# A fused attention and mixture kernel: reordered slots and prologue, and output projections that give token rows directly

## The chip, the cores and the metric

The kernel runs on one core of one Trainium2 chip. The metric is the device time of one execution in microseconds; three runs of the kernel before took 592.08, 593.14 and 593.7 us, median 593.14.

The engines are TensorE (PE; its weight loads are listed apart as PEld), VectorE (DVE), ScalarE (ACT), GpSimd (POOL) and SyncE (SP), which issues most transfers. Each runs its own list of instructions in order and they meet at semaphores.

## The reference

Everything is float32. 32 images of 36 patches become tokens, get a class token and 32 text tokens, and go through one attention and one mixture layer:

```
tok = patches @ W + b                       # (32, 36, 256), patches have 768 values
h = layernorm([cls, tok] + pos) * gamma + beta
h = concat([h, txt])                        # 69 rows of 256 per image
h = h + softmax(q k^T / 8 + bias) v @ Wo    # q, k, v of layernorm(h), 16 heads of 64
logits = layernorm(h) @ gate_w              # 8 experts, the best two kept
s = silu(x @ Wu[e]) * (x @ Wv[e])           # x = layernorm(h), 64 wide for each expert
out = h + sum over the two experts of weight * (s @ Wo[e])
```

## The kernel before

**Groups, bodies, slots.** The images are worked in 8 groups of 4 (276 token rows, COLS). Almost all dense products are held transposed, with features on partitions and the 276 rows as columns. A precise product is made of three matmuls (`three`, L373): each operand is split in a high part (`_hi`, rounded) and a low part (`_lo`, the rest), and hi x hi, hi x lo and lo x hi are added up in PSUM. The weights come in 17 pieces through a staging buffer of two places; ScalarE casts a piece to its high part and VectorE subtracts to get the low part (`piece`, L532 and L663; the places in the order of work in `split_at`, L253).

The program is a software pipeline: bodies b = -1 to 9, each of 8 slots n. In body b attention works on group b, one head pair m = 8b + n per slot, while the front (patch tokens, layernorm, transposes) works on group b + 1 and the back (Wo's second half, layernorm, gate, experts) on group b - 1. In each slot TensorE does: scores of pair m + 2, context of pair m, the jobs of the list `first`, the transposed probabilities of pair m + 1, the jobs of the list `second` (L509 to L528). `slot_jobs` (L53) writes both lists out by hand. Before the change `first` begins with vback (a transpose of v) and vT, and `second` with q and k of pair m + 3.

Each job writes one of three PSUM banks psD in turn (`Job`, L93), and must find the bank evacuated by the engine that empties the job three before it (`taken`). The evacuations stand in each engine's own order: ScalarE L610 to L656, VectorE L846 to L916, GpSimd L951 to L987.

**Softmax.** After scores, VectorE adds the bias (L858) and takes the maximum (L863), GpSimd subtracts it (L967), ScalarE takes exp (L643), VectorE sums (L894) and inverts (L896), GpSimd multiplies (L982), and TensorE transposes the result one slot later (L491).

**Wo and Wdown.** `woa` (pairs 0 to 3, slots 5 and 6) and `wob` (pairs 4 to 7, slot 0 of the next body) multiply with Wo stationary (128 x 128) and the context moving (276 columns), one job per half of the 256 outputs (L420). The result is transposed: ScalarE copies woa to `wo_part` (L565), VectorE adds wob to it (L686), and the job `aback` in slot 1 transposes the sum back to 92 token rows on partitions (3 tiles of 92, L429 to L435), from where VectorE adds it to the residual `h_res` (L693). `down` (slot 7) does the same for the experts' output: ScalarE copies (L567), `yback` in slot 0 of the next body transposes, VectorE adds the residual into y (L695), SP stores.

**Prologue.** ScalarE's queue issues ten loads of constants, gamma and beta among them, each broadcast to 128 partitions (L599). SP loads patches, half of Wtok, two weight pieces and text, stores the relative-position table and reads it back skewed as the bias, stores the token rows, and then goes on with piece 2 and the following ones (L322 to L341). In body -1 the patch tokens are made in slot 1, their statistics in slot 2, the affine step in slot 3, the transposes xf in slot 5; weight pieces 0 and 1 are split in slot 2, piece 2 in slot 4.

Of the kernel before, what the change touches and what calls it, by code (L numbers as in the profile page):

```python
# [13 lines left out]
P = 128  # L14
# [6 lines left out]
D = 256  # L21
# [21 lines left out]
BANKS = 3  # L43
REP = -(-(P + NPATCH - 1) // NPATCH)
# [8 lines left out]
def slot_jobs(b, n):  # L53
# [4 lines left out]
    first = pair_job("vback", m + 1) + pair_job("vT", m + 2)  # L58
    second = qk
    tok = [("tok", t, 0) for t in ([0, 1] if b < 0 else [b + 2]) if t < XTILES]  # L60
    if n == 0:
        first += [("yback", k - 1, 0), ("yback", k - 1, 1), ("wob", k, 0)]
        second = qk + [("wob", k, 1)]
    elif n == 1:
        first += [("aback", k, 0), ("aback", k, 1)]
        second = qk + tok
    elif n == 2:
        second = qk + [("xb", k, 0), ("xb", k, 1)]
    elif n == 3:
        first += [("logit", k, 0), ("u", k, 0), ("v", k, 0)]  # L70
        second = qk + [("u", k, 1), ("v", k, 1)]
    elif n == 4:
        first += [("u", k, 2), ("v", k, 2)]
        second = qk + [("u", k, 3), ("v", k, 3)]
    elif n == 5:
        first += [("xf", f, 0), ("xf", f, 1), ("woa", a, 0)]
    elif n == 6:
        first += [("wT", k, 0), ("woa", a, 1)]
        second = qk + [("mix", k, i) for i in range(FT)]
    else:  # L80
        second = qk + [("down", k, 0), ("down", k, 1)]
# [4 lines left out]
BODIES = range(-1, GROUPS + 2)  # L86
# [38 lines left out]
RUNS_UPTO = [sum(len(r) for r in RUNS[:t + 1]) for t in range(XTILES)]  # L125


def build(nc, xp, txt, wtok, btok, cls, pos, gamma, beta, wqkv, wo, table, gatew, wup, wdown, onehot, h0, skewed, out):
    with ExitStack() as ctx:
# [9 lines left out]
        def pair_of(name, shape):  # L139
# [14 lines left out]
        gammab = sb("gammab", [P, D])  # L154
        betab = sb("betab", [P, D])
# [46 lines left out]
        select_f = act_f[0:E, :, 0:P]  # L202
# [7 lines left out]
        tok_consts, affine_consts, table_consts, gate_const, wtok_loaded = map(  # L210
            sem, ("tok_consts", "affine_consts", "table_consts", "gate_const", "wtok_loaded"))
# [8 lines left out]
        piece_loaded = [sem(f"piece_loaded{i}") for i in range(2)]  # L220
# [13 lines left out]
        tok_gamma, tok_final, tok_stored, txt_copied, text_loaded, stored = map(  # L234
            sem, ("tok_gamma", "tok_final", "tok_stored", "txt_copied", "text_loaded", "stored"))
# [8 lines left out]
        def part(w, *index):  # L244
# [8 lines left out]
        split_at = {(-1, 2): [0, 1], (-1, 4): [2], (-1, 5): [3], (-1, 6): [4], (-1, 7): [5],  # L253
                    **{(0, n): [6 + n] for n in range(SLOTS)}, (1, 0): [14], (1, 1): [15], (1, 2): [16]}

        def staged(i):
            shape = pieces[i][1].shape
            v = stage[:, i % 2, 0:int(np.prod(shape[1:]))]
# [20 lines left out]
        def _(sp):  # L279
            def load_piece(i):  # L280
                if i >= 2:
                    sp.wait_ge(piece_split, i - 1)
                sp.dma_start(staged(i), pieces[i][0]).then_inc(piece_loaded[i % 2], 16)
# [5 lines left out]
            def store_tok(t):  # L289
                sp.wait_ge(tok_final, t + 1)  # L290
                for img, images_, row, at, count in RUNS[t]:
                    sp.dma_start(h0[img:img + images_, row:row + count, :].rearrange("b s e -> (b s) e") if images_ == 1
                                 else h0[img:img + images_, row:row + count, :],
                                 tokx[t % 2][at:at + images_ * count, :]).then_inc(tok_stored, 16)
# [8 lines left out]
            def load_res(g):  # L303
                sp.wait_ge(tok_stored, 16 * RUNS_UPTO[g + 1])
# [5 lines left out]
                if g >= 2:  # L310
                    for i in range(2):
                        job = Job("yback", g - 2, i)
# [3 lines left out]
            def store_out(g):  # L316
                for i in range(2):
                    job = Job("yback", g, i)
# [6 lines left out]
            load_piece(0)  # L325
            load_text(0)
            load_piece(1)
# [8 lines left out]
            store_tok(1)  # L336
            copy_txt(0)
            load_x(2)
            load_text(1)
            for i in range(2, 6):  # L340
                load_piece(i)  # L341
            for b in range(0, GROUPS + 2):
                if 0 <= b - 2:
                    store_out(b - 2)
                if b < GROUPS:
# [692 lines left out]
```

## Time and profile before

| what | us |
|---|---|
| median of three runs | 593.14 |
| the profiled execution | 593.4 |
| its span, first to last instruction | 591.7 |
| TensorE busy | 524.8 (89%) |
| VectorE busy | 346.3 (59%) |
| ScalarE busy | 297.2 (50%) |
| GpSimd busy | 219.2 (37%) |
| first scores start | 38.2 |

Times in rows are microseconds from the span's start, unless marked ns. Ends of matmuls are modelled, and matmuls overlap, so a step is read from start to start. "Idle before" is the idle time of the engine ahead of an instruction, and the name behind an arrow is what released it. "Issue" is time in which the engine waited for nothing that the profile shows. The granted clock is given as a share of TensorE's full speed.

### The profile page before, as it was taken

What the parts mean: (1) busy time and instruction counts of PE and PEld (TensorE: products, weight loads), DVE (VectorE), ACT (ScalarE), POOL (GpSimd) and SP (SyncE); (2) the same over time, 40 slices, a digit from 0 to 9 for tenths busy, and PEclk for the clock granted to TensorE, in tenths of its full rate; (3) what the DMA queues carried; (4) which work ended last, traced back from release to release, by engine and by line L of the source; (5) the groups of instructions that cost most, each with busy time, mean ns of one, the idle gap of its engine ahead of it and who ended that gap; (6) DMA issues with size and microseconds to landing.
All of it is one profiled execution on the core that took longest, in us unless ns stands there. A gap on an engine that the chain in (4) does not pass through costs nothing.

```text
span 591.7 us, 13697 instructions
## 1 busy us (share of the span) xinstructions
PE 524.8 (89%) x5434; PEld 486.5 (82%) x5434; DVE 346.3 (59%) x798; ACT 297.2 (50%) x704; POOL 219.2 (37%) x232
## 2 busy tenths in 40 slices
PE   4258988999999999999999999999999999999574
PEld 3257878988898998999898889998898889898574
DVE  2536574778536854577546854577456754666331
ACT  1236656465545655366635554465535554655121
POOL 2205343435243434334433524244423434345022
PEclk9659989999999999999999998999899999999877
DMA  8332222110001000110011000200010000100000
GB/s 231 100 107 84 82 61 65 38 31 17 1 15 62 20 1 1 49 37 11 1 32 46 20 1 2 63 22 12 1 36 14 11 1 6 35 2 3 19 0 20
DMA packets 14101, 20.11 MB, mean 34 GB/s; under 512 B 2305, under 2 KB 10422, under 8 KB 14006
## 3 DMA queue, kind: packets, MB, share of 16 engines
q1 hardware_dynamic: 13219, 18.44, 10.7%
q10 hardware_dynamic: 818, 0.79, 0.5%
q8 instruction: 44, 0.72, 0.5%
q14 instruction: 20, 0.16, 0.1%
HBM read 15.15 MB, written 5.13 MB: 34 GB/s over the span
## 4 chain that ended last, share of the span: by engine, by line
PE 77%; DVE 9%; issue 5%; POOL 3%; ACT 3%; DMA 2%; DVEq 0%; ACTq 0%; SPq 0%
PE psD L374 15%; PE psD L375 14%; PE psD L376 14%; PE psS L483 7%; PE psC L503 6%; PE psD L419 6%; PE psT L491 5%; PE psD L394 4%; POOL sT_lo L978 2%; PE psD L435 2%; DVE xn_text L750 1%; PE psD L395 1%; DVE sm L894 1%; DVE prob L858 1%; DVE above L819 1%
## 5 line engine op out<-in xcount | busy, mean ns | idle before, releaser
L982 POOL TENSOR_TENSOR prob<-prob,rc 69x552 f32<-69x552 f32 x64 | 73.7, 1152 | 177.1 <-DVE rc L896 177.0
L374 PE MATMUL psD<-XT_hi,Wqkv_hi 128*128 128x276 f32 x384 | 125.8, 328 | 12.4 <-DVE XT_lo L661 6.8
L967 POOL TENSOR_TENSOR prob<-prob,mx 69x552 f32<-69x552 f32 x64 | 72.1, 1126 | 113.7 <-DVE mx L863 113.7
L375 PE MATMUL psD<-XT_lo,Wqkv_hi 128*128 128x276 f32 x384 | 113.4, 295 | 0.0
L376 PE MATMUL psD<-XT_hi,Wqkv_lo 128*128 128x276 f32 x384 | 112.7, 293 | 0.0
L894 DVE TENSOR_REDUCE sm<-prob 69x8 f32<-69x552 f32 x64 | 46.3, 723 | 101.5 <-ACT prob L643 101.0
L374 PEld LDWEIGHTS psD<-XT_hi,Wqkv_hi 128*128 128x128 f32 x384 | 74.9, 195 | 14.4 <-issue 7.2
L375 PEld LDWEIGHTS psD<-XT_lo,Wqkv_hi 128*128 128x128 f32 x384 | 75.1, 195 | 0.0
L376 PEld LDWEIGHTS psD<-XT_hi,Wqkv_lo 128*128 128x128 f32 x384 | 74.6, 194 | 0.0
L858 DVE TENSOR_TENSOR prob<-psS,bias 69x552 f32<-69x552 f32 x64 | 46.5, 727 | 37.6 <-PE psS L483 36.7
L483 PE MATMUL psS<-K,Q 64*69 64x69 f32 x1024 | 48.9, 231 | 15.8 <-issue 15.8
L483 PEld LDWEIGHTS psS<-K,Q 64*69 64x69 f32 x1024 | 40.3, 140 | 26.0 <-issue 23.7
L623 ACT CAST ctxT_hi<-psC 128x276 fp32r<-128x276 f32 x64 | 24.8, 388 | 65.5 <-PE psC L503 65.4
L633 ACT COPY PT<-psT 69x552 f32<-69x552 f32 x64 | 39.2, 612 | 26.1 <-PE psT L491 22.4
L863 DVE TENSOR_REDUCE mx<-prob 69x8 f32<-69x552 f32 x64 | 46.3, 724 | 2.2
L503 PE MATMUL psC<-PT,V 69*64 69x69 f32 x1024 | 45.7, 231 | 0.8 <-ACT PT L633 0.8
L561 ACT COPY V<-psD 69x512 f32<-69x512 f32 x64 | 37.2, 582 | 13.6 <-PE psD L419 13.6
L643 ACT ACTIVATE prob<-prob 69x552 f32<-69x552 f32 x64 | 42.6, 665 | 2.5 <-POOL prob L967 2.5
L491 PE MATMUL psT<-ident,prob 69*69 69x69 f32 x512 | 43.4, 229 | 0.0
L419 PE MATMUL psD<-ident,vT 128*69 128x128 f32 x256 | 43.1, 292 | 0.0
L491 PEld LDWEIGHTS psT<-ident,prob 69*69 69x69 f32 x512 | 41.9, 145 | 0.3 <-POOL prob L982 0.3
L503 PEld LDWEIGHTS psC<-PT,V 69*64 69x64 f32 x1024 | 36.5, 137 | 5.6 <-issue 1.1
(151 smaller groups left out, 1170.5 us busy)
## 6 DMA issues: line engine op xcount, KB each, us to landing
xt<-xp SPq DMA_DIRECT2D x9, 384.0 KB, 3.3
stage<-wqkv SPq DMA_DIRECT2D x8, 384.0 KB, 4.2
out<-act_f SPq DMA_DIRECT2D x8, 276.0 KB
h_res<-h SPq DMA_DIRECT2D x4, 276.0 KB
xt<-h SPq DMA_DIRECT2D x4, 276.0 KB
text<-txt SPq DMA_DIRECT2D x8, 128.0 KB, 2.1
h<-txt SPq DMA_DIRECT2D x8, 128.0 KB
stage<-wup SPq DMA_DIRECT2D x4, 256.0 KB, 2.7
```

The source lines that it names most:

```text
L374: pe.matmul(out_ap, w[0], x[0], start=first, stop=False)
L375: pe.matmul(out_ap, w[0], x[1], start=False, stop=False)
L376: return pe.matmul(out_ap, w[1], x[0], start=False, stop=last)
L419: mm = pe.transpose(ps[0:S, P * b:P * b + P], vT[:, S * b:S * b + S], ident[:, :])
L483: mm = pe.matmul(psS[0:S, h, at], Q[m % 2][r, at], K[m % 2][r, at], start=True, stop=True)
L491: mm = pe.transpose(psT[0:S, h, S * b:S * b + S], prob[m % 2][:, GB * h + b, :], ident[0:S, 0:S])
L503: mm = pe.matmul(psC[r, 0, at], V[m % 2][:, b, r], PT[:, h, at], start=True, stop=True)
L858: dve.tensor_tensor(prob[m % 2][:].rearrange("p (h b) k -> p h b k", h=2), psS[0:S, :, 0:COLS].rearrange("p h (b k) -> p h b k", b=GB), bi ...
L863: dve.tensor_reduce(mx[m % 2][:], prob[m % 2][:], AX.X, ALU.max).then_inc(max_ready, 1)
L894: dve.tensor_reduce(sm[m % 2][:], prob[m % 2][:], AX.X, ALU.add).then_inc(sum_ready, 1)
L967: pool.tensor_tensor(pr[:], pr[:], mx[m % 2][:].unsqueeze(2).to_broadcast((S, 2 * GB, S)), ALU.subtract).then_inc(shifted, 1)
L982: pool.tensor_tensor(pr[:], pr[:], rc[m % 2][:].unsqueeze(2).to_broadcast((S, 2 * GB, S)), ALU.mult).then_inc(probs_ready, 1)
```

## The change

1. **Order in the slots.** q and k of pair m + 3 go to `first`, vback and vT to `second` (in slot 5 vback and vT stay first). woa1 moves from slot 6 to slot 5. ScalarE evacuates q and k ahead of the copy PT, and in four slots takes exp between the jobs of `first`. VectorE does token statistics and affine in slot 2 between the maximum and the sum, top-2 and the text's normalisation behind the jobs of `first`, and the back's statistics behind the reciprocal. GpSimd makes the first two low parts of slot 7 ahead of the softmax subtraction.
2. **Rows directly.** woa, wob and down hold 92 token rows of the context (or of s) stationary and move the 256 columns of Wo (or Wdown), so that PSUM gets token rows. Job 0 makes row tiles 0 and 1, job 1 tile 2. VectorE adds them to h_res, and down's into y. The jobs aback and yback, wo_part's copies and the last body go.
3. **Prologue.** gamma and beta come as one row each and are spread by a matmul with ones (affine_row); 20 transposes of ident into a free bank run first on TensorE and 36 more behind the patch jobs (`keep_clock`). The staging buffer has a third place (in act_f), so piece 2 loads at the start; casts and low parts of pieces have places of their own (hi_at, lo_at). Piece 3 is loaded ahead of the copies of the next group. The counter tok_stored is split in two.

```
 def slot_jobs(b, n):
...
+    v = pair_job("vback", m + 1) + pair_job("vT", m + 2)
...
+    first, second = {
+        0: (qk + [("wob", k, 0)], [("wob", k, 1)] + v),
+        1: (qk, tok + v),
+        2: (qk, v + [("xb", k, 0), ("xb", k, 1)]),
+        3: (qk + [("logit", k, 0), ("u", k, 0), ("v", k, 0)], [("u", k, 1), ("v", k, 1)] + v),
+        4: (qk + [("u", k, 2), ("v", k, 2)], [("u", k, 3), ("v", k, 3)] + v),
+        5: (v + [("xf", f, 0), ("xf", f, 1), ("woa", a, 0)] + qk, [("woa", a, 1)]),
+        6: (qk + [("wT", k, 0)], v + [("mix", k, i) for i in range(FT)]),
+        7: (qk, v + [("down", k, 0), ("down", k, 1)]),
+    }[n]
...
-BODIES = range(-1, GROUPS + 2)
+BODIES = range(-1, GROUPS + 1)
...
+        later = {**{(0, n): [6 + n] for n in range(SLOTS)}, (1, 0): [14], (1, 1): [15], (1, 2): [16]}
+        hi_at = {(-1, 1): [0], (-1, 2): [1, 2], (-1, 5): [3], (-1, 6): [4], (-1, 7): [5], **later}
+        lo_at = {(-1, 4): [0], (-1, 5): [1, 2], (-1, 6): [3, 4], (-1, 7): [5], **later}
...
+            buffer = act_f[:].rearrange("p t c -> p (t c)") if i % STAGES == 2 else stage[:, i % STAGES, :]
...
             load_text(0)
-            load_piece(1)
+            for i in range(3):
+                load_piece(i)
...
             store_tok(1)
+            load_piece(3)
             copy_txt(0)
...
-                    for p in range(first, first + HALF):
-                        if i == 0:
-                            pe.wait_ge(ctx_lo, g * PAIRS + p + 1)
-                        mm = three(ps[:, 0:COLS], [w[:, p, P * i:P * i + P] for w in Wo],
-                                   [c[:, p, :] for c in ctxT], p == first, p == first + HALF - 1)
...
                     for t in ((0, 1), (2,))[i]:
+                        rows, at = slice(RT * t, RT * t + RT), D * (t % 2)
+                        for p in range(first, first + HALF):
+                            if t == 0:
+                                pe.wait_ge(ctx_lo, g * PAIRS + p + 1)
+                            hi, lo = (c[:, p, rows] for c in ctxT)
+                            pe.matmul(ps[0:RT, at:at + D], hi, Wo[0][:, p, :], start=(p == first), stop=False)
+                            pe.matmul(ps[0:RT, at:at + D], hi, Wo[1][:, p, :], start=False, stop=False)
+                            mm = pe.matmul(ps[0:RT, at:at + D], lo, Wo[0][:, p, :], start=False, stop=(p == first + HALF - 1))
...
+            def keep_clock(count):
+                for _ in range(count):
+                    pe.transpose(psS[:, 1, 0:P], ident[:, :], ident[:, :])
+            pe.wait_ge(masks_made, 1)
+            keep_clock(20)
...
+            act.dma_start(Wtok[:, 0:3, :], wtok[:, 0:3, :]).then_inc(wtok_loaded, 16)
+            for dst, src, landed in ((affine_row[:, 0, :], gamma.unsqueeze(0), affine_consts),
+                                     (affine_row[:, 1, :], beta.unsqueeze(0), affine_consts),
+                                     (cls32, cls[0].partition_broadcast(BATCH), cls_consts),
+                                     (pos32, pos[0].partition_broadcast(BATCH), cls_consts),
+                                     (onehot_sb, onehot, table_consts), (table_sb, table, table_consts),
+                                     (posb[0:NPATCH, :], pos[1:NTOK, :], tok_consts),
+                                     (posb[NPATCH:PK, :], btok.unsqueeze(0), tok_consts), (gate_f[:], gatew, gate_const)):
                 act.dma_start(dst, src).then_inc(landed, 16)
...
-                    for j in first:
+                    early = [j for j in first if j[0] in ("q", "k") and n != 5]
+                    for j in early:
...
+                    for j in first[len(early):]:
+                        dense(*j)
+                        if waiting and (j[0], j[2]) in (("wob", 0), ("u", 0), ("u", 2), ("xf", 1)):
+                            exp(m + 2)
+                            waiting = False
...
-                    if kind == "aback":
+                    if kind == "woa":
                         dve.wait_ge(res_loaded[g % 2], 16 * (g // 2 + 1))
...
+                    dve.tensor_tensor(y[:, tiles, :] if kind == "down" else res, rows, res, ALU.add).then_inc(free, 1)
```

## Rows read from the trace of the kernel before

**Rows 1.** The page: busy time by engine, and the granted clock in 40 slices.

```profile
PE 524.8 (89%) x5434; PEld 486.5 (82%) x5434; DVE 346.3 (59%) x798; ACT 297.2 (50%) x704; POOL 219.2 (37%) x232
...
PEclk9659989999999999999999998999899999999877
```

**Rows 2.** Engines by stretch: length; busy us (x instructions) per engine, clock, DMA share, GB/s.

```profile
0.00:26.20 26.20, 9.92 (x32) 6.80 (x32) 10.44 (x34) 5.33 (x10) 6.50 (x18) 0.87 0.58 156
...
26.20:38.20 12.00, 4.64 (x19) 3.98 (x19) 1.78 (x5) 2.40 (x8) 0.00 (x0) 0.50 0.47 154
...
38.20:102.90 64.70, 56.58 (x622) 52.43 (x622) 39.49 (x73) 39.50 (x85) 26.51 (x21) 0.93 0.25 75
...
281.90:347.40 65.50, 62.76 (x678) 58.36 (x679) 41.02 (x96) 35.18 (x85) 26.20 (x27) 1.00 0.08 22
...
544.90:591.70 46.80, 29.23 (x169) 27.25 (x167) 14.09 (x42) 9.54 (x25) 9.36 (x13) 0.76 0.04 13
```

**Rows 3.** TensorE groups by shape: busy us, mean ns | idle before.

```profile
L374 PE MATMUL psD<-ctxT_hi,Wo_hi 128*128 128x276 f32 x128 | 39.1, 306 | 0.0
...
L374 PE MATMUL psD<-XB_S,Wdown_hi 128*128 128x276 f32 x64 | 21.6, 337 | 1.5 <-POOL sT_lo L978 0.8
...
L435 PE MATMUL psD<-ident,aT 128*92 128x128 f32 x96 | 13.1, 272 | 1.8 <-ACT aT L567 1.1 <-DVE aT L686 0.6
```

**Rows 4.** TensorE in order of time, 301 to 326 us: start, length.

```profile
301.59 0.81 PE L435 MATMUL psD<-ident,aT 128*92 128x128 f32 x6
...
302.46 0.29 PE L375 MATMUL psD<-ctxT_lo,Wo_hi 128*128 128x276 f32 x1
...
303.74 0.29 PE L376 MATMUL psD<-ctxT_hi,Wo_lo 128*128 128x276 f32 x1
...
312.86 2.75 PE L394 MATMUL psD<-Wtok,xt 128*128 128x256 f32 x12
...
315.54 0.48 PE L395 MATMUL psD<-posb,where 37*128 37x256 f32 x1
...
324.51 0.23 PE L444 MATMUL psD<-Wgate,XB_S 128*92 128x16 f32 x1
...
325.16 0.23 PE L444 MATMUL psD<-Wgate,XB_S 128*92 128x16 f32 x1
```

**Rows 5.** Waits: engine, line, releaser: us in total, times, longest.

```profile
PE psS L483 <- issue: 15.8, 24, 1.7
...
PE psD L374 <- DVE act_f L702: 5.1, 6, 1.0
```

**Rows 6.** All engines in order of time, one slot of the ramp.

```profile
50.75 0.96 DVE L661 TENSOR_TENSOR Wqkv_lo<-stage,Wqkv_hi 128x768 fp32r<-128x768 f32 x1
...
53.19 1.11 POOL L967 TENSOR_TENSOR prob<-prob,mx 69x552 f32<-69x552 f32 x1 [0.51 <-DVE mx L863]
...
55.28 0.72 DVE L894 TENSOR_REDUCE sm<-prob 69x8 f32<-69x552 f32 x1 [1.82 <-ACT prob L643]
```

**Rows 7.** The chain of waits up to 35 us: start, length, what.

```profile
8.26 5.01 PE psD L394 x12
...
18.61 1.73 DVE Wqkv_lo L661 x2
...
26.57 5.07 DMA stage<-wqkv
...
31.67 0.84 ACT Wqkv_hi L534
...
33.49 0.84 DVE XT_lo L661 x4
```

**Rows 8.** The chain of waits from 583 us on.

```profile
583.91 0.40 ACT aT L567
...
584.44 0.62 PE psD L435 x4
...
585.09 0.69 DVE act_f L695
```

More of the change, by code:

```diff
@@ L43 @@
 BANKS = 3
+STAGES = 3
 REP = -(-(P + NPATCH - 1) // NPATCH)
@@ L682, in dense @@
                     lo_part(XB[1][:, i, :], ps[:, 0:COLS], XB[0][:, i, :]).then_inc(free, 1)
-                elif kind == "wob":
-                    first = Job("woa", g, i)
-                    dve.wait_ge(taken[first.bank], first.before + 1)
-                    dve.tensor_tensor(aT[:, i, :], ps[:, 0:COLS], wo_part[:, i, :], ALU.add).then_inc(free, 1)
-                elif kind in ("aback", "yback"):
+                elif kind in ("woa", "wob", "down"):
                     tiles = slice(0, 2) if i == 0 else slice(2, TILES)
@@ L690, in dense @@
                     res = h_res[g % 2][:, tiles, :]
[L691 removed]
+                    if kind == "woa":
                         dve.wait_ge(res_loaded[g % 2], 16 * (g // 2 + 1))
[L693 to L695 removed]
+                    if kind == "wob":
+                        first = Job("woa", g, i)
+                        dve.wait_ge(taken[first.bank], first.before + 1)
+                    dve.tensor_tensor(y[:, tiles, :] if kind == "down" else res, rows, res, ALU.add).then_inc(free, 1)
                 elif kind == "logit":
@@ L865, in _ @@
                         shift_of("back", b - 1)
-                    if front and n == 3:
-                        for t in tiles:
-                            tok_affine(t)
                     if front and n == 4:
@@ L875, in _ @@
                         normalise_back(b - 1)
+                    if front and n == 2:
+                        for t in tiles:
+                            tok_stats(t)
+                    for j in first:
+                        dense(*j)
+                    if front and n == 2:
+                        for t in tiles:
+                            tok_affine(t)
+                    if back and n == 3:
+                        top2_compare(b - 1)
                     if front and n == 4:
@@ L896, in _ @@
                         dve.reciprocal(rc[m % 2][:], sm[m % 2][:]).then_inc(recip_ready, 1)
+                    if back and n == 1:
+                        back_stats(b - 1)
                     for j in second:
                         dense(*j)
-                    if front and n == 2:
-                        for t in tiles:
-                            tok_stats(t)
                     if back and n == 3:
@@ L955, in _ @@
                     m = PAIRS * b + n
-                    if n == 3:
+                    if front and n == 4:
+                        power("front", b + 1)
+                    if back and n == 7:
+                        for t in range(2):
+                            low_part(b - 1, t)
+                    if alive(m + 2):
+                        pool.wait_ge(max_ready, m + 3)
+                        pr = prob[m % 2]
+                        pool.tensor_tensor(pr[:], pr[:], mx[m % 2][:].unsqueeze(2).to_broadcast((S, 2 * GB, S)),
+                                           ALU.subtract).then_inc(shifted, 1)
+                    if n == 2:
                         for t in tiles:
```

209 lines of the change are left out of this document (84 added, 125 removed).

## The prediction, made before the change was run

> **What bounds it now.** I read the page first, then engines by stretch. TensorE is busy 89% of the span and the next engine, VectorE, 59% [rows 1]. The stretches say more [rows 2]. In one body of the steady part, 281.9 to 347.4 us, TensorE is busy 62.8 of 65.5 us at the full clock (1.00, 2.4 GHz), VectorE 41.0, ScalarE 35.2: TensorE alone sets the end there, and each microsecond given to it is lost. Three other stretches are not like that: up to 26.2 us TensorE works 9.9 us, from 26.2 to 38.2 it works 4.6 of 12 at the half clock (0.50, 1.2 GHz), and the tail after 544.9 us has 29.2 busy in 46.8. The ramp between 38.2 and 102.9 leaves 8 us of 64.7 idle. So the change is three questions: what TensorE has to do per group, which waits inside a body go, and how much of the 38 us before the first scores goes.
>
> **TensorE's work per group.** Now Wo takes 48 matmuls and Wdown 24: the group counts are 128 and 64 for one of three lines over 8 groups [rows 3]. Each moves 276 columns; ten steps between 302.46 and 303.74 make 0.128 us each [rows 4], so 72 x 0.128 = 9.2 us. The 12 transposes of aback and yback (96 over 8 groups [rows 3]) go: from the start of six at 301.59 to the second Wo matmul at 302.46 are 0.87 us [rows 4], of which the first Wo matmul has an estimated 0.22, so 0.65 for six and 1.3 for twelve. After: for each of 3 row tiles 8 x 3 matmuls for Wo and 4 x 3 for Wdown, 108 in all, with 256 moving and 92 stationary columns. No row shows that shape. Column rate: the patch matmuls put 12 of 256 columns, in two passes each, into 312.86 to 315.54 us, 0.22 each [rows 4], so one pass of 256 is at least 0.109. Weight side: eight gate matmuls, with the same 92 stationary columns and hardly any moving ones, take from 324.51 to 325.16 [rows 4], 0.08 each: loading 92 columns would not hold back 0.109. Upper end: 0.128, if the rate of now is a cost per matmul that neither count changes. I take 0.110, because 276 columns at the column rate would be 0.118 and 0.128 therefore looks like the 128-column load, which shrinks. 108 x 0.110 = 11.9, minus 10.5: **+1.4 us per group** (ends +1.3 and +3.3).
>
> The Trainium skill speaks against the change more than my sum does ("TensorE: Matmul & The Clock Gate", section "Back-to-back issue gap"): a warm step lasts N / 2.4 ns plus 2.5. For 276 columns that gives 0.118, where the trace has 0.128; by the page the old work would be 9.7, the new 11.8, +2.0 per group, and the total 588.
>
> **Waits inside a body.** Scores wait 24 times, 15.8 us, for "issue" [rows 5]: in the code this is the evacuation of k, the last job of the slot, which ScalarE does after exp, while the scores that need it come next on TensorE. With q and k first in the slot, other jobs lie between. By their places in the timeline two of them lie in each body (slots 2 and 5), sixteen of the 24, at about 0.55 each: 1.1 us per body gone. The other eight are in the ramp. In slot 4 a bank waits for VectorE's u evacuation, 5.1 us in 6 cases [rows 5], 0.85 each; u now stands ahead of the text normalisation and the top-2 ranking in VectorE's order, so I take it out. New waits: vT becomes the job that needs the bank of u3 (slot 4) or u1 (slot 3), whose evacuation stands behind the sum and reciprocal on VectorE; a row half of Wo fills a bank for 24 matmuls, 2.6 us, before VectorE may add it, and VectorE's sum of the softmax queues behind that wait. No row shows these; nothing at one end, and 2 us per body at the other (two waits as long as the longest 1.0 of the u row [rows 5]). I take 0.6, near the low end, because the sum has a slot of slack: its probabilities are needed half a slot later. Body: 1.4 - 1.1 - 0.85 + 0.6 = 0. **Seven bodies: 0.** ScalarE loses four copies per group, VectorE trades two adds for longer ones; neither bounds a body [rows 2], so nothing. Woa now reads the residual in slot 5 of its own body, not in the next one: the load is issued before slot 0, so five slots cover it; uncovered it would cost a transfer like the 5.07 of [rows 7], once. On GpSimd two low parts go ahead of the softmax subtraction in slot 7; exp, sum and the transposes queue behind it, covered by the same slack; without it about 1.5 us per body, two parts no longer than the 1.11 of the subtraction [rows 6].
>
> **Prologue.** The chain [rows 7] goes: patch matmuls at the half clock (8.26, 5.01 us), splitting of two weight pieces on VectorE ahead of the token affine (1.73), then the load of piece 2 (26.57, 5.07 us), which ScalarE's cast waits for in front of the casts of XT (31.67), VectorE's XT_lo ending at 34.33. After:
> - A third buffer lets piece 2 load at the start, and its cast runs slots earlier. From 26.2 remain six transposes, 2 x 0.81 at the half clock [rows 4], casts of 544 columns, under the 0.84 of the 768-column cast, and 0.84 of XT_lo [rows 7]: 29.5 instead of 34.3, -4.8 us.
> - Weight splitting moves behind: -1.7.
> - Twenty transposes run before the loads land, so the patch matmuls may meet the full clock: 5.01 against 2.68 for the same 12 [rows 4, 7], -2.3.
> - The two broadcasts of 128 rows become two rows, a matmul and a copy, off the patch path; but posb and btok are now the last of ScalarE's queue but one, four issues later: +0.5 (0 to 2).
> - On SP's queue the third piece goes ahead of the bias store, and piece 3 ahead of a text copy, a patch load and a text load; they wait on work that ends before 26 us, so nothing.
>
> **Prologue: -8.3 us** (ends -4 and -11).
>
> **Ramp.** One loop sets the slot there [rows 6]: VectorE's low part of a weight piece (50.75), add and max, GpSimd's subtraction (53.19), exp, the sum at 55.28; from the low part to the next sum 4.5 us, then the reciprocal and again a piece: 5.5 per slot. Taking k's evacuation away doesn't open it, and a piece's cast now comes after the evacuations of vback and vT. I credit nothing of the eight ramp waits. **0** (-6 to +4).
>
> **Tail.** A hand-off (copy at 583.91, transposes, add at 585.09) lasts 1.2 us [rows 8]; three go after the last scores (two Wdown, one Wo), 3.6, and the first add (0.69) hides behind the second part's matmuls twice, 1.2. The added work is 11.9 - 9.2 = 2.7. **-2.1.** The dropped last body had only yback.
>
> Sum: -8.3 + 0 + 0 - 2.1 = -10.4, on the profiled execution's 593.4 us (span 591.7), which is 0.26 above the median of the three runs: **583 us**.
>
> **Rivals.**
> 1. *Row matmuls keep the 0.128 step* (slower). Place: Wo and Wdown in every group. Price 108 x 0.018 x 8 = 15.5 us: 598.5. It decides from 0.122 us on, where 108 x 8 x 0.012 eats the 10.4. For it: the 0.128 is explained by no row; against: the gate's 0.08 step. 0.12.
> 2. *Banks and VectorE's order take the place of the removed waits*: 2 us per body instead of 0.6, 7 x 1.4 = 9.8: 593, no change. For it: only three banks, as the u row shows; against: earlier exp. 0.12.
> 3. *More waits go than I credit*: no new waits (-4.2) and most of the eight ramp waits (15.8 / 24 x 8 = 5.3): 573. For it: 8 us idle in the ramp [rows 2]; against: the loop of rows 6. 0.20.
> 4. *The transposes don't do what they are placed for*: the patch matmuls start at the half clock, which stood at 0.50 after 26.2 us too, though a few transposes ran [rows 2]: +2.3, 585.5. The Trainium skill has this as a rule (same page, "Part 4: PE-mode transpose"): a transpose does not bring on the full clock. No run here shows it yet. 0.10.
>
> My forecast has 0.46. Forecast, 3 and 4 are faster: 0.76; 2 is the same, 0.12 (a difference under 0.3%, some 1.8 us, can't be told from none here); 1 is slower, 0.12. The range runs from below rival 3, 570, to rival 2, 593; rival 1 and a rest below 570 stay out.
>
> **What would show it.** Steps between row matmuls of 0.11 us; the first scores near 30 us instead of 38.2; patch matmuls of 2.7 us; no "issue" wait ahead of scores in the bodies; a body of 65 to 66 us. Wrong if the step is 0.128, if a body exceeds 67 us through waits for taken banks, or if the first scores come after 35 us.

## The result, and the profile after

The changed kernel takes **596.01 us** (median of 6 runs, 594.35 to 596.96), the kernel before, beside it on the same chip, 593.42 (592.08 to 594.69): a ratio of 1.0042, 95% interval 1.0022 to 1.0063. It is slower by 2.6 us, where 583 us, 10 us less, was forecast. The profiled execution took 596.96 us, the longest of the six; its span is 595.1. A ratio leaves out executions over 1.5% above the fastest of their kernel, while a median takes all in, so in what follows a ratio need not be the quotient of the medians.

The page of the kernel after: busy time, and the granted clock in 40 slices.

```profile
PE 554.7 (93%) x5684; PEld 512.8 (86%) x5684; DVE 329.6 (55%) x798; ACT 286.4 (48%) x673; POOL 215.8 (36%) x233
...
PEclk8889989999899999999899999999999999999877
```

Against [rows 1] every other engine has less to do and TensorE has 29.9 us more, 10.3 of it ahead of the first scores (24.9 against 14.6), where the added transposes run. Engines by stretch, after (length; busy us and instructions of PE, PEld, DVE, ACT, POOL; clock; DMA):

```profile
0.00:10.40 10.40, 5.55 (x22) 4.42 (x22) 0.00 (x0) 2.38 (x3) 2.79 (x14) 1.00 0.82 287
10.40:34.70 24.30, 19.33 (x88) 15.06 (x88) 12.33 (x39) 6.06 (x16) 3.38 (x5) 0.72 0.51 109
34.70:98.00 63.30, 56.72 (x632) 52.35 (x633) 41.55 (x74) 36.82 (x79) 24.02 (x21) 0.95 0.27 82
98.00:166.80 68.80, 66.38 (x704) 61.76 (x703) 42.31 (x101) 37.57 (x89) 27.93 (x29) 0.98 0.05 15
232.20:299.10 66.90, 66.17 (x704) 61.78 (x703) 38.21 (x95) 33.81 (x81) 26.10 (x27) 0.97 0.08 22
299.10:364.50 65.40, 64.67 (x704) 60.27 (x703) 38.22 (x95) 33.81 (x81) 26.14 (x27) 1.00 0.08 22
496.80:595.10 98.30, 80.32 (x739) 74.79 (x738) 42.42 (x109) 34.50 (x82) 27.06 (x30) 0.87 0.04 13
```

Of these, 299.1 to 364.5 answers to the body of [rows 2]: 65.4 us against 65.5, TensorE now busy in all but 0.7 of it. The body ahead of it has the same instructions and takes 1.5 us longer, with a clock of 0.97 instead of 1.00. The rest, by the same marks (first scores, scores of slot 10, of slot 18, of slot 58, end):

| stretch | before | after | difference | forecast |
|---|---|---|---|---|
| to the scores of slot 10 | 102.9 | 98.0 | -4.9 | -8.3 |
| (of it to the first scores) | 38.2 | 34.7 | -3.5 | -8.3 |
| first full body | 65.5 | 68.8 | +3.3 | 0 |
| five bodies more | 328.4 | 330.0 | +1.6 | 0 |
| rest | 94.9 | 98.3 | +3.4 | -2.1 |

The row matmuls are new. TensorE in order of time, after, in one Wo job of a steady body at full clock:

```profile
347.31 0.28 PE L428 MATMUL psD<-Wo_lo,ctxT_hi 128*92 128x256 f32 x1
347.43 0.28 PE L429 MATMUL psD<-Wo_hi,ctxT_lo 128*92 128x256 f32 x1
...
348.49 0.28 PE L429 MATMUL psD<-Wo_hi,ctxT_lo 128*92 128x256 f32 x1
```

Ten steps from 347.31 to 348.49 are 0.118 us each (0.117 as the mean over the five steady bodies), where [rows 4] had 0.128 for 276 columns and the forecast 0.110. The waits of TensorE before, in the five bodies from 168.4 to 496.8 us (total, times, longest):

```profile
PE psS L483 <- issue: 5.1, 10, 0.6
PE psD L374 <- DVE act_f L702: 4.3, 5, 1.0
PE psD L462 <- DVE act_f L707: 2.6, 5, 0.5
```

And after, from 232 to 497 us, four bodies:

```profile
PE psD L401 <- ACT V L574: 2.3, 4, 0.6
```

Both views are whole. In the bodies both waits of [rows 5] are gone, and with them a third, of the mix jobs (L462), 0.5 us a body. One is new: the transposes xb (L401) wait 0.6 us a body behind ScalarE's evacuation of V. The chain up to 35 us, after (start, length, what), against [rows 7]:

```profile
3.39 7.11 DMA wo_part<-table
...
10.55 0.63 PE psC L518 x2
...
11.34 5.46 PE psD L391 x12
...
26.00 0.87 POOL rs_front L936
...
28.23 1.56 PE psD L397 x6
...
34.67 0.73 PE psS L481 x16
```

The DMA of piece 2 and the weight splitting, 6.8 us of [rows 7], are gone; but the patch matmuls start 3.1 us later than before and still run at half clock. TensorE stood behind the bias table's matmul, whose two loads are now late in ScalarE's queue and landed at 10.50. This execution is an extreme: in the nine other traces of kernels with this prologue (from the runs below) the table's matmul starts at 8.9 to 9.9 us instead of 10.55, the patch matmuls at 10.0 to 10.3, the first scores come at 31.6 to 32.4 and those of slot 10 at 94.0 to 96.9.

The chain of the tail after (L456 is mix, L467 the row Wdown), against [rows 8]:

```profile
580.50 0.46 DVE act_f L721
...
581.48 0.78 POOL sT_lo L946
...
582.40 0.49 PE psD L467
...
589.01 0.13 PE psD L469
589.16 0.42 DVE act_f L709
```

No copy and transposes stand between Wdown and VectorE's add any more; 36 row matmuls do, most of them at half clock (0.21 us a step until 587.2).

Slot 7 in the two bodies above, after, shows where the extra 1.5 us lie:

```profile
288.60:299.10 10.50, 10.50 (x101) 10.18 (x100) 3.98 (x8) 4.13 (x10) 5.50 (x7) 0.84 0.01 2
355.50:364.50 9.00, 9.00 (x101) 8.65 (x100) 4.01 (x8) 4.16 (x10) 5.56 (x7) 1.00 0.00 0
```

The same 101 matmuls, TensorE busy in all of both, and the clock at its lower level for 3.4 us (from 290.3) of the first. In the bodies such falls come at 157.1, 290.3 and 488.2 us, in the kernel before at 357.4 and 422.3, each time in slot 7, at most 1.9 us behind the start of its scores, which follow the mix jobs. Two more of 3.4 us, at 519.0 and 549.7, lie in the rest (before: one, at 545.2). The prediction has no word on this.

### The profile page after: what moved, and what is told of

It reads as the page before. It is cut to its first block, busy times and chain, and to the rows that moved or that the text cites. A ratio compares the mean times of both kernels' runs of the same rounds, so it can differ in the third digit from the quotient of the medians.

```text
span 595.1 us, 14139 instructions
## 1 busy us (share of the span) xinstructions
PE 554.7 (93%) x5684; PEld 512.8 (86%) x5684; DVE 329.6 (55%) x798; ACT 286.4 (48%) x673; POOL 215.8 (36%) x233
## 4 chain that ended last, share of the span: by engine, by line
PE 79%; ACT 7%; DVE 6%; issue 3%; POOL 2%; DMA 1%; ACTq 0%; DVEq 0%
PE psD L371 12%; PE psD L372 10%; PE psD L373 10%; PE psC L503 6%; PE psS L481 6%; PE psT L491 5%; PE psD L391 4%; PE psD L427 4%; PE psD L416 4%; PE psD L429 4%; PE psD L428 4%; PE psD L467 2%; PE psD L468 2%; PE psD L469 2%; ACT prob L609 2%
## 5 line engine op out<-in xcount | busy, mean ns | idle before, releaser
L999 POOL TENSOR_TENSOR prob<-prob,rc 69x552 f32<-69x552 f32 x64 | 72.3, 1130 | 174.3 <-DVE rc L910 174.3
L982 POOL TENSOR_TENSOR prob<-prob,mx 69x552 f32<-69x552 f32 x64 | 70.8, 1107 | 131.5 <-DVE mx L878 131.5
L373 PEld LDWEIGHTS psD<-XT_hi,Wqkv_lo 128*128 128x128 f32 x384 | 75.8, 197 | 0.0
L637 ACT CAST ctxT_hi<-psC 128x276 fp32r<-128x276 f32 x64 | 24.9, 389 | 77.9 <-PE psC L503 77.9
L427 PE MATMUL psD<-Wo_hi,ctxT_hi 128*92 128x256 f32 x192 | 55.1, 287 | 0.0
L428 PE MATMUL psD<-Wo_lo,ctxT_hi 128*92 128x256 f32 x192 | 53.7, 280 | 0.0
L429 PE MATMUL psD<-Wo_hi,ctxT_lo 128*92 128x256 f32 x192 | 53.7, 280 | 0.0
L568 ACT COPY Q<-psD 128x276 f32<-128x276 f32 x64 | 25.0, 390 | 53.7 <-PE psD L373 53.7
L609 ACT ACTIVATE prob<-prob 69x552 f32<-69x552 f32 x64 | 42.5, 664 | 10.6 <-POOL prob L982 10.4
L481 PE MATMUL psS<-K,Q 64*69 64x69 f32 x1024 | 46.1, 229 | 0.5 <-issue 0.5
L503 PEld LDWEIGHTS psC<-PT,V 69*64 69x64 f32 x1024 | 36.9, 139 | 10.6 <-ACT V L574 6.1
```

Of the source, the lines that this page charges most:

```text
L373: return pe.matmul(out_ap, w[1], x[0], start=False, stop=last)
L427: pe.matmul(ps[0:RT, at:at + D], hi, Wo[0][:, p, :], start=(p == first), stop=False)
L428: pe.matmul(ps[0:RT, at:at + D], hi, Wo[1][:, p, :], start=False, stop=False)
L429: mm = pe.matmul(ps[0:RT, at:at + D], lo, Wo[0][:, p, :], start=False, stop=(p == first + HALF - 1))
L481: mm = pe.matmul(psS[0:S, h, at], Q[m % 2][r, at], K[m % 2][r, at], start=True, stop=True)
L503: mm = pe.matmul(psC[r, 0, at], V[m % 2][:, b, r], PT[:, h, at], start=True, stop=True)
```

## Experiments

The theory to begin with: TensorE sets the end, the row projections cost it more than forecast, the new order and prologue give about as much back, and the clock takes the rest. The rival: a row step costs what was forecast, and new waits ate the gain.

**The two halves apart.** The kernel before with the row projections alone (Wo here, Wdown in the same way):

```diff
-mm = three(ps[:, 0:COLS], [w[:, p, P * i:P * i + P] for w in Wo],
-           [c[:, p, :] for c in ctxT], p == first, p == first + HALF - 1)
+pe.matmul(ps[0:RT, at:at + D], hi, Wo[0][:, p, :], start=(p == first), stop=False)
+pe.matmul(ps[0:RT, at:at + D], hi, Wo[1][:, p, :], start=False, stop=False)
+mm = pe.matmul(ps[0:RT, at:at + D], lo, Wo[0][:, p, :], start=False, stop=(p == first + HALF - 1))
...
```

> The kernel before, its order and prologue kept, with the row projections alone (woa, wob and down give token rows; aback, yback and the copies go). Theory A, TensorE's time sets the end and the rows cost it more: 108 matmuls at the 0.117 us that the changed kernel shows are 12.6 us against 10.5 for 72 at 0.128 and 12 transposes, +2.1 us in each of 8 groups, some 3 us back in the tail: about 607 us. Rival B, the rows are free because copies, transposes and hand-offs go with them, and the new order or the prologue is what costs: 593 us or less.

Measured: 608.53 us, ratio 1.0252 (1.0205 to 1.0299). A. The five steady bodies take 68.1 us against 65.3, each with a fall of the clock in slot 7.

The change with the transposed projections put back, so order and prologue alone:

```diff
-        0: (qk + [("wob", k, 0)], [("wob", k, 1)] + v),
-        1: (qk, tok + v),
+        0: (qk + [("yback", k - 1, 0), ("yback", k - 1, 1), ("wob", k, 0)], [("wob", k, 1)] + v),
+        1: (qk + [("aback", k, 0), ("aback", k, 1)], tok + v),
...
```

> The changed kernel, its order and prologue kept, with the transposed projections of before put back (aback in slot 1, yback in slot 0 behind q and k, the last body back). Theory A: 2.1 us per group less, some 3 more in the tail: about 582 us, a body of 63.3 us between the same scores. Rival B: 596 us or more, since the order is what costs.

Measured: 586.88 us, ratio 0.9877 (0.9838 to 0.9915). A in its sign, 5 us short of its size: bodies of 64.9, and again a fall in each of the five steady ones. So the rows cost and the order gives, but 14.4 and -7.3 make +7.1, not 2.6. The falls differ from kernel to kernel, and they had to be taken out to see the two halves.

**What sets the row step.** 72 of the 108 row matmuls per group with 128 stationary columns:

```diff
-rows, at = slice(RT * t, RT * t + RT), D * (t % 2)
+wide = P if t < 2 else RT
+rows, at = slice(RT * t, RT * t + wide), D * (t % 2)
...
-pe.matmul(ps[0:RT, at:at + D], hi, Wo[0][:, p, :], start=(p == first), stop=False)
+pe.matmul(ps[0:wide, at:at + D], hi, Wo[0][:, p, :], start=(p == first), stop=False)
...
```

> The changed kernel, but the row matmuls of the first two of three row tiles (72 of 108 per group) take 128 stationary columns instead of 92, the other 36 rows of the result being read by nobody. Count and moving columns stay. Theory A (the prediction's: the step is set by the load of the stationary columns): those 72 steps go from 0.117 towards 0.127, 0.72 us per group, total 596.3 + 5.8 = 602. Theory B (the step goes by the moving columns, 0.127 / 276 = 0.46 ns each and 0.117 / 256 = 0.46): all steps stay 0.117, total 596 to 597.

Measured: 596.74 us, ratio 1.0060 (1.0036 to 1.0085): B. TensorE in order of time in this run, one Wdown job:

```profile
359.42 0.28 PE L470 MATMUL psD<-Wdown_lo,XB_S 128*128 128x256 f32 x1
...
360.60 0.28 PE L471 MATMUL psD<-Wdown_hi,sT_lo 128*128 128x256 f32 x1
```

Ten steps in 1.18 us, 0.118 with 128 stationary columns as with 92. The load of the stationary columns does not set the step; 0.128 / 276 and 0.118 / 256 are both 0.46 ns per moving column (two points that lie so near can't tell a rate per column from a fixed part in each step).

**The prologue.** The change without its 20 and 36 transposes:

```diff
-            keep_clock(20)
...
-                    if (b, n) == (-1, 1):
-                        keep_clock(36)
```

> The changed kernel without the 20 and the 36 transposes that are to hold the clock. If they do nothing for the patch matmuls (which took 5.5 us with them): 595 to 597 us, patch matmuls 5 us again. If they hold the clock for the second patch tile and the first projections: 598 to 600 us, the second tile's 12 matmuls above 4 us instead of 2.9.

Measured: 596.91 us, ratio 1.0048 (1.0029 to 1.0067): as with them. The patch matmuls took 4.69 us without the transposes and 5.46 with them. The clock by stretch in the kernel after shows how:

```profile
6.95:10.37 3.42, 1.21 (x3) 0.29 (x2) 0.00 (x0) 1.09 (x2) 0.00 (x0) 1.00 1.01 359
10.37:17.19 6.82, 6.48 (x15) 4.42 (x16) 3.33 (x11) 0.00 (x0) 1.22 (x2) 0.50 0.52 65
```

The transposes ran from 2.60 to 7.10 us, 0.22 us each where a steady body has 0.11 (0.65 for six), so at the half clock, and the full clock came at 6.95 (the 1.00 of the stretch up to 10.4 us in the result is that of its end). TensorE then waited for the table and was busy 1.2 of 3.4 us; at 10.37 the clock fell, and at 11.34 the patch matmuls began. Not every execution does this. Of the eleven traces with the 20 transposes the clock rose at 6.7 to 7.2 us in seven, and fell again at 10.1 to 10.6 in all of them; in the other four it first rose at 14.8 to 15.0. The 12 patch matmuls took 4.3 to 5.5 us in the eleven and 4.2 to 5.4 in the six traces without the transposes, never the 2.7 of the forecast.

The change with ScalarE's loads in the order of before (the two of the table and the two of posb ahead of the others), and the table matmul first again:

```diff
+pe.wait_ge(table_consts, 16 * 2)
+pe.matmul(psC[0:HEADS, 0, 0:NREL], table_sb, onehot_sb, start=True, stop=True).then_inc(rel_done, 1)
 pe.wait_ge(ones_ready, 1)
 pe.wait_ge(affine_consts, 32)
...
-pe.wait_ge(table_consts, 16 * 2)
-pe.matmul(psC[0:HEADS, 0, 0:NREL], table_sb, onehot_sb, start=True, stop=True).then_inc(rel_done, 1)
...
```

> The changed kernel with ScalarE's loads in the order of before (table, pos and btok ahead of gamma, beta and the class token) and the table matmul ahead of the spreading matmul. If the late table (TensorE waits for it until 10.6 us) is what takes the prologue's gain: patch matmuls start near 8.4 us instead of 11.3, first scores near 32 instead of 34.7, total 593 us. If the start of the ramp is set by weight pieces or the softmax loop: first scores earlier, but the scores of pair 10 at 98 us as now and the total 596 us.

Measured: 594.96 us, ratio 1.0018 (0.9995 to 1.0041). The patch matmuls start at 9.39 us and the first scores come at 31.5 instead of 34.7; and in the profiled run the 3.2 us last to the end (span 591.9). But 34.7 is the late execution described above: against the 31.6 to 32.4 of the nine other traces the new order of the loads gains little or nothing there. By the ratios the whole is 1.4 us faster than the change (1.0018 against 1.0042), with intervals that overlap. Both of these edits together, on the order alone:

> Order and prologue of the change with the transposed projections of the kernel before, the constants of the prologue loaded and used in the order of the kernel before, and no clock transposes. Theory A (the late constants cost the first scores 3.2 us, as the run with the constants alone showed, and nothing takes it back): the 586.9 of the same kernel without this edit, minus 3.2, 583.5. Rival B (the ramp waits for the weight pieces, so an earlier start is given back there, as most of it was with the row projections): 586 to 587, with the first scores near 30 us but the second body starting where it did, at 94.7.

Measured: 589.45 us, ratio 0.9891 (0.9844 to 0.9938): neither. First scores at 34.3 us, 2.0 later than in the kernel it was made from, with the clock at half for 10.2 us from 23.5. The patch matmuls start at 11.0 instead of 10.1, since TensorE now waits until 9.0 for gamma and beta, whose spreading matmul stands ahead of them. The 3.2 us that theory A took came from the one late execution. Which executions meet which clock in the prologue is not settled here.

**What makes the clock fall.** Three edits of the order alone, each meant to part the mix jobs from the small matmuls or to fill them. First mix early:

```diff
-        6: (qk + [("wT", k, 0)], v + [("mix", k, i) for i in range(FT)]),
+        6: (qk + [("wT", k, 0)], pair_job("vback", m + 1) + [("mix", k, i) for i in range(FT)]
+            + pair_job("vT", m + 2)),
```

> Order and prologue of the change with the transposed projections, and in slot 6 the four mix jobs go ahead of the vT job instead of behind it, so that six 276-column matmuls of vT stand between the mix jobs and the small score matmuls of slot 7. No work is added or left out. Theory A (TensorE's clock falls in slot 7 because mix, which waits for banks, and the small score and context matmuls lie back to back): the seven falls of 3.4 us at half clock in the seven bodies go, each about 1.6 us: bodies 63.3 instead of 64.9, total 586.9 - 7 x 1.6 = 575.7. Rival B (the falls hang on the whole load of the body, not on the neighbours of the mix jobs): falls stay, at 586 to 588, or move to another slot. Rival C (mix, nearer to its operands, waits for them): bodies 65.5 to 66, total 591 to 594.

Measured: 598.27 us, ratio 1.0049 (1.0022 to 1.0077). A is refuted; nearest is C, for another reason: mix waits, but mostly for its banks (behind V and act_f, 3.9 us in five bodies), not for its operands. And the falls are longer, 6.8 to 10.2 us in four bodies of six; the two bodies without one take 64.3 and 64.4. The same edit on the changed kernel:

> The changed kernel with the four mix jobs of slot 6 ahead of vT. Theory A (the clock falls in slot 7 are caused by mix, scores and context lying together): the four to five falls in the bodies and the tail go, 1.5 us each: 596.3 - 6 to 7.5 = 589 to 590, bodies 65.3 without exception. Rival B (falls do not depend on the neighbours): 596. Rival C (mix waits for its operands): 600 or more.

Measured: 615.75 us, ratio 1.0253 (1.0160 to 1.0346). C's time here too; the bodies of the profiled execution (607.02 us) with falls are 69.3 to 69.7 us, those with none 66.3 and 66.4.

Mix longer:

```diff
-pe.matmul(ps[:, 0:COLS], select[:, i, :], wT[0][:, :], start=True, stop=False)
-mm = pe.matmul(ps[:, 0:COLS], select[:, i, :], wT[1][:, :], start=False, stop=True)
+for _ in range(4 if i == FT - 1 else 1):
+    pe.matmul(ps[:, 0:COLS], select[:, i, :], wT[0][:, :], start=True, stop=False)
+    mm = pe.matmul(ps[:, 0:COLS], select[:, i, :], wT[1][:, :], start=False, stop=True)
```

> Order and prologue of the change with the transposed projections; the two matmuls of the last mix job are made four times over (each time started anew, so the result stays), six matmuls more of 0.127 us, 0.76 us more TensorE work per body, between the mix jobs and the scores of slot 7. Theory A (the clock falls because TensorE does too little in the mix jobs and the scores after them): some or all falls go, and a body with more work is shorter: 64.9 - 1.6 + 0.76 = 64.1, total 581 to 582. Rival B (the falls do not depend on it): 64.9 + 0.76 = 65.7, total 592.

Measured: 597.28 us, ratio 1.0027 (1.0000 to 1.0054). Neither exactly: a fall in each steady body, which takes 65.6 us (64.9 + 0.76) where the fall lasts 3.4 us and 67.2 where it lasts 6.8. More matmuls of the mix kind don't hold the clock. Mix split:

```diff
-        6: (qk + [("wT", k, 0)], v + [("mix", k, i) for i in range(FT)]),
-        7: (qk, v + [("down", k, 0), ("down", k, 1)]),
+        6: (qk + [("wT", k, 0)], v + [("mix", k, 0), ("mix", k, 1)]),
+        7: ([("mix", k, 2), ("mix", k, 3)] + qk, v + [("down", k, 0), ("down", k, 1)]),
...
```

> Order and prologue of the change with the transposed projections; of the four mix jobs the last two move from the end of slot 6 to slot 7, between scores and context, and VectorE takes them after the maximum, so no mix job waits for a bank that a mix job just filled (some 0.9 us of waits per body now). No work is added. Theory A (the clock falls follow the idle time of TensorE among the mix jobs): the falls go, body 64.9 - 1.6 - 0.5 to 0.9 = 62.4 to 62.8, total 570 to 575. Rival B (falls do not depend on that idle time): falls stay, bodies 64 to 65, total 581 to 588. Rival C (context and its copies, now later, are waited for): bodies over 65, total over 588.

Measured: 581.16 us, ratio 0.9769 (0.9720 to 0.9818), spread from 577.58 to 587.03. The trace is of the execution of 587.03 us; in it the falls stayed, one in each body of 64.7 us. B, as far as this one trace shows; not much of the mix jobs' waiting went with it (1.7 us over the whole run, against 2.0 in the order alone).

What mix, unlike the rest of the dense work, has of its own is that it contracts 8 of TensorE's 128 rows. So these rows alone were changed, from E = 8 to RT = 92, with zeros in the added ones (set by two copies on ScalarE, once, ahead of the first scores):

```diff
-        select = sb("select", [E, FT, P], F32R)
+        select = sb("select", [RT, FT, P], F32R)
...
-        wT = pair_of("wT", [E, COLS])
+        wT = pair_of("wT", [RT, COLS])
...
```

> Order and prologue of the change with the transposed projections; the mix matmuls contract 92 rows instead of 8, the added rows of both operands being zero: same count, same columns, same waits, same result. Theory A (the clock falls because the mix matmuls use only 8 of TensorE's 128 rows): the falls in the bodies go, 7 x 1.6 us: 575 to 577. Rival B (rows in use do not matter): bodies 64.9 with a fall each, total 586 to 588.

Measured: **572.13 us**, ratio 0.9685 (0.9606 to 0.9764). That is 14.8 us less than the order alone by the medians and 11.4 by the ratios, with intervals that don't touch. A. Three of its four runs lie within 0.13 us, with a mean clock of 0.98; the fourth took 580.62 with 0.954, so an execution with 92 rows can still meet the lower clock. Groups of TensorE by shape (busy us, mean ns, idle before), the order alone and then this run:

```profile
L459 PE MATMUL psD<-wT_hi,select 8*128 8x276 f32 x32 | 11.8, 378 | 2.0 <-DVE wT_lo L683 1.0
L460 PE MATMUL psD<-wT_lo,select 8*128 8x276 f32 x32 | 9.6, 301 | 0.0
```

```profile
L459 PE MATMUL psD<-wT_hi,select 92*128 92x276 f32 x32 | 10.7, 347 | 3.3 <-ACT V L573 2.0 <-DVE wT_lo L687 1.0
L460 PE MATMUL psD<-wT_lo,select 92*128 92x276 f32 x32 | 9.1, 289 | 0.0
```

Slot 7 of one body, the order alone and then this run:

```profile
412.50:421.80 9.30, 9.30 (x89) 9.00 (x88) 3.25 (x7) 4.46 (x11) 5.47 (x7) 0.82 0.01 2
```

```profile
404.60:412.40 7.80, 7.80 (x87) 7.49 (x86) 3.31 (x7) 4.54 (x11) 5.57 (x7) 1.00 0.01 2
```

And the clock on the page of this run:

```profile
PEclk9989999999999999999999999999999999999887
```

As many mix matmuls as before, and from the first of them to the scores 2.00 us against 1.90, idle time among them no less; only the rows differ. In this trace the fall, 1.5 us a body, is gone, and from 73.1 to 537 us the clock stays full. Of the 16.4 us between the two profiled executions 10.5 lie in the six bodies and 5.5 behind them. The Trainium skill ("TensorE: Matmul & The Clock Gate", section "A second HAM failure mode: psum-queue depth-cycling") lays such swings to many short idle times while PSUM banks are taken in turn. The place agrees in part, since the mix jobs take the banks in turn, though they wait little (2.0 us in all eight groups), and so does mix early, where more idle time (6.4 us) came with longer falls; but with 92 rows these waits are still there (3.3 us) and the falls are not.

**The change without falls.** The same edit on the changed kernel, the kernel before and the rows alone:

> The changed kernel with mix matmuls that contract 92 rows (zeros added) instead of 8. Theory A (the falls go here too, and the row projections cost their 2.0 us on TensorE in each of eight groups): 572.1 of the order alone with this edit, plus 16 to 17, 588 to 589; bodies 65.3 to 65.4 each with no fall. Rival B (in the changed kernel the falls have another cause): falls stay, 595 to 597.

> The kernel before with mix matmuls that contract 92 rows instead of 8. Theory A (it has only two falls in its bodies, 0.8 us each, and some in the tail, so it loses little by them): 588 to 591. With the changed kernel at 588 to 589 the change is then worth nothing even without the falls. Rival B (its time hangs on the falls as much as that of the order alone, 14.8 us): 579.

> The kernel before with the row projections alone, and mix matmuls that contract 92 rows. Theory A (the row projections cost TensorE 2.1 us in each group less the waits that lie in the same slots; of their 14.4 us over the kernel before, the falls in five bodies were some 1.5 each): bodies 66.6 to 66.8 with no fall, total 596 to 599. Rival B (without falls the row projections cost nothing): total as the kernel before with this edit, 588 to 591.

Measured (median us, ratio to the kernel before, length of a steady body in the profile):

| mix on 92 rows | median | ratio, interval | body |
|---|---|---|---|
| kernel before | 590.61 | 0.9932, 0.9905 to 0.9960 | 65.3 |
| rows alone | 606.37 | 1.0197, 1.0142 to 1.0252 | 67.4 |
| order and prologue alone | 572.13 | 0.9685, 0.9606 to 0.9764 | 63.4 |
| the change, both | 589.64 | 0.9920, 0.9885 to 0.9955 | 65.4 |

The first two are A (589.64 is 0.6 over its range). The rows alone missed both theories: 606.37 where A had 596 to 599, since its bodies went from 68.1 only to 67.4, a fall there costing 0.7 us and not the 1.5 taken from the other kernels; in these bodies TensorE still has waits that can take up part of it, which is argued and not shown. In the five steady bodies none of the four traces has a fall; the changed kernel keeps one in its first full body, at 120.7 us. Now the halves nearly add up: rows +15.8 and +17.5 (8 groups at about 2.0), order and prologue -18.5 and -16.7, together -1.0, which the two intervals can't tell from nothing. Engines over the five steady bodies: kernel before, order alone, and the change, each with this edit.

```profile
167.30:494.10 326.80, 313.71 (x3387) 291.80 (x3386) 205.00 (x475) 176.31 (x425) 130.82 (x135) 1.00 0.07 21
```

```profile
158.80:475.80 317.00, 312.39 (x3386) 290.93 (x3385) 189.22 (x475) 177.09 (x425) 130.96 (x135) 1.00 0.08 21
```

```profile
163.20:490.20 327.00, 322.43 (x3508) 301.15 (x3507) 191.24 (x475) 169.34 (x405) 130.82 (x135) 1.00 0.07 21
```

The order takes 9.8 us away, 8.5 of it idle time of TensorE (13.1 idle against 4.6). The rows add 10.0, all of it TensorE's work. In 0.2 us out of 327 the exchange is even.

Last, both mix edits on the order alone:

> Order and prologue of the change, transposed projections, mix matmuls that contract 92 rows, and the last two mix jobs between scores and context of slot 7. Theory A (no falls, and the waits among the mix jobs go too): bodies 63.4 - 0.5 = 62.9, total 568 to 569. Rival B (without falls those waits come back elsewhere): bodies 63.4, total 572.

Measured: 575.13 us, ratio 0.9684 (0.9622 to 0.9746). Bodies of 63.3: B in the bodies, and falls at 498.4 and 542.8 us behind them in the profiled execution (580.12 us). No better than 92 rows alone; both beat both kernels by 3% or more.

## Why the prediction was wrong

Between the forecast (10.4 us less) and the profiled execution (3.4 more) lie 13.8 us. By the marks of the table 3.4 of them fall ahead of the scores of slot 10, 3.3 in the first full body, 1.6 in the five bodies behind it, and 5.5 in the rest.

**Right.** TensorE sets the end, and a body without a fall came out as forecast, 65.4 against 65.5. Both waits named in [rows 5] went. The constants came late, as the prologue's fourth item had it, by more. The ramp lies inside its bounds, 63.3 us against 64.7: its scores' waits went from 8.6 to 0.5 us, but context now waits for V (4.2) and a transpose for GpSimd (2.3).

**The row step** was taken at 0.110 us and is 0.117 to 0.118; the group costs 108 x 0.117 - 10.5 = 2.1 us instead of 1.4, inside the bounds +1.3 and +3.3. The reason given for 0.110, that 0.128 is the load of 128 stationary columns, is refuted by the run with 128 of them. The column rate failed with it: the six patch matmuls of a tile stand as 12 entries of 0.22 us, and that an entry is two passes of 0.109 no row shows (half of 2.68 / 12 is 0.112). The gap that the Trainium skill gives for a single matmul ("TensorE: Matmul & The Clock Gate", section "Back-to-back issue gap") would be 0.109 for 256 columns and is short of the 0.117, as it was of the 0.128 of before.

**Waits inside a body.** The new order gave 2.0 us a body (326.8 to 317.0 in five), not the 1.35 of -1.1, -0.85 and +0.6. The two named waits were 1.0 and 0.85. New waits of 0.6 came as large as forecast, but at xb and not at the bank of vT. What the sum had left out is the mix jobs' wait for VectorE, 0.5 us, which went too (in all 1.75 of the 2.0). So a row step that cost 0.7 too little and waits that gave 0.6 too little cancel: the 0 for a body is right by luck.

**The prologue** was to give 8.3 us and gave 3.5 in the profiled execution, 5.8 to 6.6 in the nine other traces (first scores at 31.6 to 32.4 against 38.2). The third buffer and the moved splitting gave what was forecast (the 4.8 and 1.7 are gone from the chain). Two steps failed: "-2.3" for the transposes, which gave nothing like it in any trace, and "+0.5 (0 to 2)" for the later constants, which cost 3.1 in the profiled execution and some 1.8 to 2.0 in the others (patch matmuls from 10.0 to 10.3 against 8.26). That is rival 4 in its result but not by its mechanism: in most traces the full clock did come with the transposes, and it fell again behind the wait for the constants. The rule of the Trainium skill that was cited there ("TensorE: Matmul & The Clock Gate", section "Part 4: PE-mode transpose") is not what this trace shows: 6.95 us, with only transposes run so far. Four of the eleven traces agree with it, and whether these transposes run in the mode that the page means the trace, which lists them as matmuls, doesn't say. In the pair of kernels with 92 rows the forecast was close, at slot 10: 101.8 to 94.4, -7.4.

**The first body** was counted with the steady ones. In it context waits 1.2 us for V and xb 1.1, twice its wait in the later bodies; together with a fall these make 68.8 us, +3.3.

**The tail** was to give 2.1. The stretch behind the scores of slot 58 cost 3.4 (2.8 with 92 rows), of which 2.5 lie ahead of the last scores, with the fall at 519.0 among them. From the last scores on (533.7 before, 536.2 after) it cost 0.9, 58.0 to 58.9; with 92 rows 1.8. The step that failed is "the added work is 2.7", which counts one Wo and one Wdown. Behind the last scores there are one Wo and two Wdown, 144 x 0.117 - 96 x 0.128 = 4.6 us at the full clock, and the last Wdown runs mostly at the half. Of the hand-offs' 4.8, about 2.3 was TensorE's idle time (three steps of 0.86 to 0.92 into the transposes in the kernel before), and that did go.

**The clock** was put at nothing: the sum has no term for falls of it inside the bodies. With 92 rows on both sides the change is worth -1.0 us (589.64 against 590.61), as it stands +2.6; so by the medians some 3.6 of the 13 us missed are the falls', each of these differences being known to 1 or 2 us only. The rest is in the points above. Rival 2 doesn't hold, since new waits came no larger than forecast. Of rival 3 there came the 0.5 us a body of the mix jobs, which the row step took up. Rival 1 named the right place and sign, at a step below its 0.122.

Open: why the falls hit some executions and bodies and not others; which of them the first 40 us meet; why falls come where no mix job stands near (519.0, and 120.7 with 92 rows); and why rows in use matter, which was shown by exchanging 8 for 92 and nothing between.

## What to carry to other kernels

Where one engine is busy 96% of a body, price each operation added to it by a step measured in the trace for the same kind of matmul, scaled by its moving columns (here 0.46 ns each), not by another kind's rate. A change of two halves can come out at nothing though each is worth 16 us: time them apart, and keep the half that pays. When a stretch with the same instructions has two lengths, look at the granted clock before looking for waits; here filling the unused rows of sixty-four small matmuls with zeros gave 2 to 15 us on four kernels by the medians, most on the order alone, while the whole change costs 2.6. And before a step of a prologue is priced from one trace, look at a second: here one execution had its first scores 2.3 us or more behind the nine others, and two expectations were built on it.

## What was not expected of the hardware

TensorE's clock fell to its lower level, 1.2 GHz, for 3.4 us at a time in stretches where TensorE was busy without a pause (10.50 of 10.50 us), just behind eight matmuls that contract 8 rows; contracting 92 rows in as many matmuls ended that in the steady bodies of five traces of five kernels. And the step of the row matmuls is the same 0.118 us for 92 and for 128 stationary columns.
